# Graph attention on one core: separate PSUM banks for high and low products, checks moved ahead of the first low part

### What is the reference?

```python
# x: 8192 x 256 f32, adj: 8192 x 8192 int32 (0 or 1)
h = relu(layernorm(x))
H = h @ W_fc + b_fc                          # 8192 x 256
s_src, s_dst = H @ w_att[:256], H @ w_att[256:]
scores = s_src[:, None] + s_dst[None, :] + b_att
scores = where(adj > 0, scores, -1e9)
out = x + softmax(scores, axis=1) @ H
```

### What does the change do?

High and low products get banks of their own: `low_acc` takes the four banks that were `turn_acc` and `side_acc`. In a row tile of the ring all 64 high products come first and then all 64 low ones. The epilogue starts behind the high products, adds the high sum divided by the sum of e to the base (one operation more), and adds the low sum at its end. In the first three row tiles the high products of four tiles go ahead of their low ones. The five operations of the check stand ahead of the first low part, and the minima that they need are found together with the maximum. The product for the mean of g stands behind the maximum's broadcast, and ScalarE makes its rows. At the start, the weights are loaded from ScalarE's queue, SyncE waits for the first group of x before it loads the others, ScalarE stores the first tiles of g ahead of the centring of group 1, and there are 44 idle turns on TensorE in the place of 40, and 12 new ones behind the first group's turns. A copy of `s_dst` goes to the branch that isn't taken.

```diff
-EARLY_PIECES = [(1, 2), (2, 4), (4, 8)]
+HIGH_FIRST = 4

...
-WARM_FIRST, WARM_EXTREMES, WARM_PARTS = 40, 4, 8
-EPI_STEPS = 7
+WARM_FIRST, WARM_SECOND = 44, 12
+EPI_STEPS = 8
...
-        least = sb("least", [P, 2])
+        least = sb("least", [P, 2, 2])

...
         acc = ctx.enter_context(nc.psum_tensor("acc", [P, RING, 512], F32))
-        turn_acc = ctx.enter_context(nc.psum_tensor("turn_acc", [P, 2, 512], F32))
-        side_acc = ctx.enter_context(nc.psum_tensor("side_acc", [P, 2, 512], F32))
+        low_acc = ctx.enter_context(nc.psum_tensor("low_acc", [P, RING, 512], F32))
+        turn_acc, side_acc = low_acc[:, 0:2], low_acc[:, 2:4]
         g_acc = acc
...
         one = ones_n[0:2]
-        spare_early, spare_late = side_acc[:, 1, 0:P], turn_acc[:, 0, 0:P]
-        least_turned, least_all = turn_acc[0:2, 1, 0:P], turn_acc[:, 1, P:P + 2]
+        spare = side_acc[:, 1, 0:P]
+        least_turned, least_all = turn_acc[0:2, 0, 0:2 * P], turn_acc[:, 0, 2 * P:2 * P + 2]
...
+        summed_high = sem("summed_high")

...
             sp.dma_start(g_ext[:, 0:DC, 0:D], x_groups[0][:, 0:DC]).then_inc(x_first_in, 16)
-            sp.dma_start(w_ext[:, :, 0:D], w_fc.rearrange("(k p) d -> p k d", p=P)).then_inc(weights_in, 16)
+            sp.wait_ge(x_in[0], 16)
             for g in range(1, NG):
...
-            idle_turns(spare_early, WARM_FIRST)
+            idle_turns(spare, WARM_FIRST)
             turn_by_tile(0, 0)
+            idle_turns(spare, WARM_SECOND)
             pe.wait_ge(w_ready, 1)
...
+            pe.wait_ge(extremes_ready, 1)
+            nc.tensor.transpose(side_acc[0:1, 0, 0:P], extremes[:, 0:1], ident[:])
+            pe.wait_ge(extremes_ready, 2)
+            nc.tensor.transpose(side_acc[0:1, 0, P:2 * P], extremes[:, 1:2], ident[:]).then_inc(extremes_turned, 1)
+            pe.wait_ge(least_ready, 2)
+            for late_tiles in range(2):
+                mm = nc.tensor.transpose(least_turned[:, late_tiles * P:(late_tiles + 1) * P], least[:, late_tiles], ident[:])
+            mm.then_inc(least_turned_psum, 1)
+            pe.wait_ge(units, 1)
+            pe.wait_ge(max_step, 1)
+            nc.tensor.matmul(max_all, one[0:1], max_row[:], start=True, stop=True).then_inc(max_all_ready, 1)
+
             pe.wait_ge(mean_rows_ready, KH)
...
             mm.then_inc(g_mean_psum, 1)
-
-            pe.wait_ge(extremes_ready, 1)
-            nc.tensor.transpose(side_acc[0:1, 0, 0:P], extremes[:, 0:1], ident[:])
-            idle_turns(spare_late, WARM_EXTREMES)
-            pe.wait_ge(extremes_ready, 2)
-            nc.tensor.transpose(side_acc[0:1, 0, P:2 * P], extremes[:, 1:2], ident[:]).then_inc(extremes_turned, 1)
-            pe.wait_ge(units, 1)
-            pe.wait_ge(max_step, 1)
-            nc.tensor.matmul(max_all, one[0:1], max_row[:], start=True, stop=True).then_inc(max_all_ready, 1)
-
-            pe.wait_ge(least_ready, 1)
-            nc.tensor.transpose(least_turned, least[:], ident[:]).then_inc(least_turned_psum, 1)
-            idle_turns(spare_late, WARM_PARTS)
+            pe.wait_ge(least_step, 2)
+            nc.tensor.matmul(least_all, one, least_diag[:], start=True, stop=True).then_inc(least_all_ready, 1)
...
             def low_product(bank, slot, t):
-                return nc.tensor.matmul(acc[:, bank, 0:D], turned_tile(slot, t), low[:, t], start=False, stop=False)
+                return nc.tensor.matmul(low_acc[:, bank, 0:D], turned_tile(slot, t), low[:, t], start=(t == 0), stop=(t == NT - 1))
...
-            def products(bank, slot, t):
-                if t == 0:
-                    high_product(bank, slot, t)
-                    return low_product(bank, slot, t)
-                low_product(bank, slot, t)
-                return high_product(bank, slot, t)
-
             pe.wait_ge(transposed, FIRST_ROWS * F)
-            pe.wait_ge(hi_ready, 1)
             pe.wait_ge(es_ready, 3)
-            for row in range(FIRST_ROWS):
-                high_product(row, row, 0)
-            pe.wait_ge(lo_dve, 1)
-            for row in range(FIRST_ROWS):
-                low_product(row, row, 0)
-            for first, end in EARLY_PIECES:
-                pe.wait_ge(lo_dve, end)
+            for t in range(HIGH_FIRST):
+                pe.wait_ge(hi_ready, t + 1)
                 for row in range(FIRST_ROWS):
-                    for t in range(first, end):
-                        mm = products(row, row, t)
-                if first == 1:
-                    pe.wait_ge(least_step, 2)
-                    nc.tensor.matmul(least_all, one, least_diag[:], start=True, stop=True).then_inc(least_all_ready, 1)
+                    high_product(row, row, t)
+            for t in range(HIGH_FIRST):
+                pe.wait_ge(lo_dve, t + 1)
+                for row in range(FIRST_ROWS):
+                    low_product(row, row, t)
+            for t in range(HIGH_FIRST, SHIFT):
+                pe.wait_ge(lo_dve, t + 1)
+                for row in range(FIRST_ROWS):
+                    high_product(row, row, t)
+                    mm = low_product(row, row, t)
             mm.then_inc(early_products, 1)
...
                         for t in range(first, end):
-                            mm = products(row, row, t)
+                            mm_high = high_product(row, row, t)
+                            mm_low = low_product(row, row, t)
                         if end == NT:
-                            mm.then_inc(summed, 1)
+                            mm_high.then_inc(summed_high, 1)
+                            mm_low.then_inc(summed, 1)
...
                     for t in range(NT):
-                        mm = products(bank, slot, t)
+                        mm = high_product(bank, slot, t)
+                    mm.then_inc(summed_high, 1)
+                    for t in range(NT):
+                        mm = low_product(bank, slot, t)
                     mm.then_inc(summed, 1)
+                pe.wait_ge(g_mean_ready, 1)
                 for i in range(FIRST_ROWS, RING):
...
             act.dma_start(g_ext[:, DC:GT, 0:D], x_groups[0][:, DC:GT]).then_inc(x_in[0], 16)
+            act.dma_start(w_ext[:, :, 0:D], w_fc.rearrange("(k p) d -> p k d", p=P)).then_inc(weights_in, 16)
             act.dma_start(wa_b[:], w_att.partition_broadcast(P)).then_inc(weights_in, 16)
...
             deviation(1)
+            stored_g(0, 0)
             for n in range(DC, GT):
                 centre(1, 1, n)
-            stored_g(0, 0)
             turned_half(1, 1, 0)
...
             group(NG - 3, 1, deviated=False)
-            group(NG - 2, 0, centred=False, deviated=False)
+            turned_y(NG - 1, 1)
+            stored_g(NG - 2, 0)
             act.preload_act_table(ACT.Exp)
+            stored_g(NG - 2, 1)
+            act.wait_ge(y_sum_step, 1)
+            for h in range(KH):
+                nc.scalar.activation(mean_rows[:, h], ones_n[:], ACT.Copy, scale=y_sum[:, h:h + 1]).then_inc(mean_rows_ready, 1)
             stored_g(NG - 1, 0)
-            act.wait_ge(extremes_ready, 2)
+            act.wait_ge(least_ready, 2)
             stored_g(NG - 1, 1)
...
                 nc.vector.tensor_reduce(y_sum[:], y_sums[:], AX.X, ALU.add).then_inc(y_sum_step, 1)
-                dve.wait_ge(y_sum_step, 1)
-                for h in range(KH):
-                    nc.vector.tensor_scalar(mean_rows[:, h], ones_n[:], y_sum[:, h:h + 1], None, ALU.mult).then_inc(mean_rows_ready, 1)
...
             nc.vector.tensor_reduce(extremes[:, 0:1], g_ext[:, 0:NT - 2, D], AX.X, ALU.max).then_inc(extremes_ready, 1)
+            nc.vector.tensor_reduce(least[:, 0], g_ext[:, 0:NT - 2, D:NE].rearrange("p t c -> p c t"), AX.X, ALU.min).then_inc(least_ready, 1)
             dve.wait_ge(g_psum, NT)
             nc.vector.tensor_reduce(extremes[:, 1:2], g_acc[:, GT - 2:GT, D], AX.X, ALU.max).then_inc(extremes_ready, 1)
+            nc.vector.tensor_reduce(least[:, 1], g_acc[:, GT - 2:GT, D:NE].rearrange("p t c -> p c t"), AX.X, ALU.min).then_inc(least_ready, 1)
             dve.wait_ge(extremes_turned, 1)
             nc.vector.tensor_reduce(max_row[:], side_acc[0:1, 0, 0:2 * P], AX.X, ALU.max).then_inc(max_step, 1)
+            dve.wait_ge(least_turned_psum, 1)
+            nc.vector.tensor_reduce(least_row[:], least_turned, AX.X, ALU.min).then_inc(least_step, 1)
             dve.wait_ge(max_all_ready, 1)
             nc.vector.tensor_scalar(neg_m[:], max_all, -1.0, None, ALU.mult).then_inc(neg_m_ready, 1)
-            dve.wait_ge(g_ready, NT)
-            nc.vector.tensor_reduce(least[:], g_ext[:, :, D:NE].rearrange("p t c -> p c t"), AX.X, ALU.min).then_inc(least_ready, 1)
+            dve.wait_ge(least_step, 1)
+            nc.vector.tensor_scalar(least_diag[:], ident[0:2, 0:2], least_row[:, 0:1], None, ALU.mult).then_inc(least_step, 1)
             dve.wait_ge(bound_step, 3)
...
                 nc.vector.tensor_tensor(shifted, x_res[:, n], b_all[:], ALU.add).then_inc(epi_step, 1)
```

(24 more changed lines are left out.)

### What does the profiler show before the change?

One profiled execution on the slowest core, in us unless ns is written; L12 is line 12 of the kernel. 1 busy time (PEld: TensorE's weight loads), 2 busy tenths in 40 slices (PEclk: granted clock), 3 DMA queues, 4 the chain that ended last, 5 costly groups with the idle time before them and its releaser, 6 DMA issues.

```text
span 994.1 us, 22282 instructions
## 1 busy us (share of the span) xinstructions
PE 981.2 (99%) x8643; PEld 872.7 (88%) x8643; DVE 734.7 (74%) x1369; ACT 87.1 (9%) x214; POOL 139.5 (14%) x262
## 2 busy tenths in 40 slices
PE   7999999999999999999999999999999999999997
PEld 6887888888888888888888888888888888888886
DVE  6998999977787667767786678767776678767611
ACT  5886700000000000000000000000000000000000
POOL 0310012111101111111101111111111110100000
PEclk9999999999999999999999999999999999999999
DMA  9999399999888888988898888988898889850000
GB/s 303 203 214 193 75 217 222 221 220 190 162 179 172 159 165 168 183 160 162 165 185 165 160 164 176 177 160 163 168 183 161 161 164 182 170 124 13 21 11 12
DMA packets 64487, 160.35 MB, mean 161 GB/s; under 512 B 6608, under 2 KB 31568, under 8 KB 64464
## 3 DMA queue, kind: packets, MB, share of 16 engines
q0 software_dynamic: 36864, 134.23, 70.7%
q1 hardware_dynamic: 26896, 25.18, 8.4%
q10 hardware_dynamic: 704, 0.66, 0.3%
HBM read 285.87 MB, written 8.39 MB: 296 GB/s over the span
## 4 chain that ended last, share of the span: by engine, by line
PE 97%; DVE 1%; ACT 1%; DMA 0%; issue 0%; ACTq 0%; DVEq 0%
PE acc L443 45%; PE acc L440 45%; PE acc L387 6%; PE turn_acc L367 1%; DMA g_mem<-x 0%; DVE g_mem L821 0%; ACT y_t L544 0%; PE turn_acc L378 0%; DVE stats L652 0%; PE side_acc L420 0%; ACT std L533 0%; ACTq L269 0%; ACT late L538 0%; ACT g_mem L614 0%; DVE late L841 0%
## 5 line engine op out<-in xcount | busy, mean ns | idle before, releaser
L440 PE MATMUL acc<-g_mem,turned 128*128 128x256 f16 x4096 | 894.3, 273 | 1.1 <-DVE g_mem L821 1.1
L443 PE MATMUL acc<-g_mem,turned 128*128 128x258 f16 x4096 | 894.4, 273 | 0.2 <-DVE g_mem L817 0.2
L443 PEld LDWEIGHTS acc<-g_mem,turned 128*128 128x128 fp8e4 x4096 | 400.7, 98 | 49.9 <-issue 0.4
L440 PEld LDWEIGHTS acc<-g_mem,turned 128*128 128x128 fp8e4 x4096 | 400.6, 98 | 48.7 <-DVE g_mem L821 1.9
L752 DVE TENSOR_SCALAR mask<-raw 128x2048 fp8e4<-128x2048 bf16 x256 | 294.2, 1211 | 0.0
L757 DVE STREAM_TRANSPOSE turned<-mask 128x512 int32<-128x512 int32 x256 | 245.6, 1017 | 0.0
L260 POOL DMA_DIRECT2D raw<-adj x256 | 138.8, 543 | 735.2 <-DVE mask L752 660.5
L829 DVE COPY e_sums<-acc 128x2 f32<-128x2 f32 x64 | 10.1, 158 | 231.4 <-PE acc L443 231.4
L387 PE MATMUL acc<-w_ext,y_t 128*128 128x258 f32 x256 | 60.5, 389 | 1.9 <-ACT y_t L544 1.9
L387 PEld LDWEIGHTS acc<-w_ext,y_t 128*128 128x128 f32 x256 | 48.4, 195 | 9.3 <-DVE w_ext L708 1.5
L841 DVE SCALAR_TENSOR_TENSOR late<-acc,rden,late 128x256 f32<-128x256 f32 x64 | 31.0, 484 | 3.5
(11 more groups left out here) (76 smaller groups left out, 119.8 us busy)
## 6 DMA issues: line engine op xcount, KB each, us to landing
raw<-adj POOLq DMA_DIRECT2D x256, 512.0 KB, 9.2
late<-x SPq DMA_DIRECT2D x64, 128.0 KB, 7.6
out<-late SPq DMA_DIRECT2D x64, 128.0 KB, 6.8
g_mem<-x SPq DMA_DIRECT2D x15, 512.0 KB, 8.8
g_mem<-x ACTq DMA_DIRECT2D x1, 256.0 KB, 4.5
g_mem<-x SPq DMA_DIRECT2D x1, 256.0 KB, 4.2
wa_b<-L_gnn_w_att ACTq DMA_DIRECT2D x1, 256.0 KB, 4.9
w_ext<-L_gnn_W_fc SPq DMA_DIRECT2D x1, 256.0 KB, 5.6
```

Of the source, the lines that this page charges most:

```text
L440: return nc.tensor.matmul(acc[:, bank, 0:D], turned_tile(slot, t), low[:, t], start=False, stop=False)
L443: return nc.tensor.matmul(acc[:, bank, 0:D + 2], turned_tile(slot, t), high_e[:, t], start=(t == 0), stop=(t == NT - 1))
```

### What were the times without the change?

| what | value |
|---|---|
| median of three runs | 994.65 us (994.53 to 995.6) |
| the profiled execution's own time | 995.74 us |
| its span in the profile | 994.1 us |
| TensorE matmul busy | 981.2 us, 99% |
| VectorE busy | 734.7 us, 74% |
| ScalarE busy | 87.1 us, 9% |
| low products, line 440 | 4,096, 273 ns each by the model, 894.3 us |
| high products, line 443 | 4,096, 273 ns each by the model, 894.4 us |

### Did it help?

Faster: a run takes 0.51% less time than it did.

The changed kernel takes 989.64 us (median of four runs, 989.10 to 990.87), the kernel before 994.77 us (994.53 to 995.60) beside it. The ratio is 0.9949 with a 95% interval of 0.9937 to 0.9960: 5.1 us faster.

What follows compares the result with a forecast made beforehand. TensorE was taken to bound the kernel, so only three edges could move: 994.65 - 1.3 (end) - 1.1 (between the stages) - 1.2 (start) = 991.05 us. It predicted 991.1 us, 8 times in 10 between 989.8 and 992.8.

Steps and rivals of the forecast that it cites:

- The middle: Second stage: TensorE's 8,192 products at 0.11 us each stay unchanged, VectorE's additional operation (about 0.48 us per row tile) included.
- The feared 1 ns per product: Second stage, strongest contrary case: ordering by high and low costs 1 ns per product, 8 us, part of about 1,003 us.
- Between the stages: From first stage to second: mean's product moved back, low parts unsplit, ScalarE not standing; the 96.09 us piece starts 1.1 us earlier.
- The end: Behind the last product: high sums ready 7 us earlier put the epilogue's early work under the low products, 1.3 us less.
- The start: First stage's beginning: idle turns hold the clock from 10 to 14 us; of a 1.9 us loss, 1.2 us is won.

### Why was the prediction right in its direction and too small in its size?

The main cause of the measured 5.1 us (994.77 to 989.64 us) is that the stops of the engines between the two stages are gone or shorter, and that the divisions of the last row tile lie under its low products. From the last maximum of the first stage to the first operation behind the last product the time went from 904.27 to 901.46 us (2.8 us), and from there to the end of the span from 5.35 to 3.02 us (2.3 us). The start adds nothing that the runs can tell from zero. The prediction had 1.1, 1.3 and 1.2 us for the three, so its time came out too long because two terms were sized too small by more than the third was too large. Point by point:

- **"The middle", the products of the second stage, stays: right.** TensorE is busy 981.1 us in the place of 981.2, and VectorE's 26 us more busy time (64 added operations of 0.48 us, whose records overlap with the next ones in part) cost nothing. The feared 1 ns per product for products ordered by high and low did not come: a row tile's 64 high products take 7.04 us and its 64 low ones 6.99, together 14.03 as before.
- **Between the stages, forecast 1.1 us: the mechanism was right, the term was mis-sized; it measured 2.8 us.** The prediction took 0.9 us from moving the mean's product behind the maximum; the first product came 1.05 us earlier. It then set the 0.8 us of checks ahead of the first low part (measured 0.8) against low parts that are no longer split and a ScalarE that need not stand at the branch, and put no price on either: 0.2 us was left for both. That is the step that failed. The second piece of products waits for the twelfth low part, and counted from the last maximum that one was ready 2.9 us earlier: 0.3 us as the first low part started earlier in spite of the checks, 1.2 us as eight low parts run at 0.405 us each with nothing between them (16 in 6.48 us), and 1.4 us as VectorE's gap behind the eighth, in which it waited for ScalarE, is gone. TensorE profits in full only if it has no backlog by then, which is what the twelve high products ahead of the low ones give. The runs: with the earlier maximum and the checks ahead of the low parts put alone into the old kernel, time 992.74 against 994.84 us, the stretch is 1.92 us shorter. With only the write of the decision put back behind the seventh low part of the changed kernel, ScalarE stands 1.89 us, VectorE 1.39 and TensorE 1.27, and the stretch is 1.30 us longer. With no high products ahead in the changed kernel it is 0.92 us longer.
- **The rule of that gap.** From the write of the decision to ScalarE's first operation behind the branch it is 1.39 us before (92.42 to 93.81) and 1.39 us with the late write in the changed kernel (89.19 to 90.58). In the changed kernel the decision is written at 87.40 us, so ScalarE could pass from about 88.8 us (an estimate, 87.40 + 1.39), and its eight early high parts last until about 89.5 us: the cost is hidden. The Trainium skill ("Advanced Engine Details and Errata", Control Flow Timing) puts a compare-and-branch at about 108 ns; the 1.39 us measured here also holds a wait on a semaphore and the load of the decision into a register, so a data-dependent branch must be priced from the trace, not from the branch alone.
- **The end, forecast 1.3 us: right for the chain, but it measured 2.3 us.** The chain of copy, two sums, scaling, reciprocal and base is 1.34 us (988.75 to 990.09) and went under the low products, as forecast. A further 1.0 us was put at nothing: from the issue of the last store to the end of the span it is 3.5 us before and 2.5 us after. With the epilogue waiting for the low sums again, and nothing else undone, the time was 1.7 us longer, and the end was back at 5.24 us: its chain is 1.85 us, with the added operation in it, and the store's part 2.88 us. So the early epilogue brings the chain's part for certain. The store's part follows from when the store starts, as the traces show in the last section: an earlier store misses a packet of instructions that holds up one of the DMA engines.
- **The start, forecast 1.2 us: wrong on the median.** The start's edits alone in the old kernel gave 994.51 against 994.61 us (0.9997, 0.9987 to 1.0007, so up to 1.3 us is not excluded by that run alone), and the changed kernel without its new idle turns took 989.35 us. The step that failed was to read a fall of the clock in one profile as the kernel's habit: with the old start, and only the part between the stages exchanged, the first twelve products with the weights took 2.85 us at a clock of 1.00. The profile of before, with 4.54 us, is one execution in which the clock had fallen. Its own time was 995.74 us, 1.1 us above the median of 994.65 us from which the 1.2 us were taken, so the median did not hold the loss that was to be won back. Beside the run with the start's edits alone the kernel before was executed thirteen times: eight took 994.03 to 994.69 us and five 995.42 to 995.82 us. That the five are executions with such a fall is likely from their time, but none of them has a trace. Besides, the turns can cost: in the changed kernel's profile the 44 turns lasted until 9.34 us, and the first real turn started at 9.17 us, 1.5 us behind the start of the centring of its first two tiles (7.66 us), whereas without the new turns it started at 8.11 us, 0.5 us behind it (7.65 us).
- **The sum.** 0.1 us for the start alone, 2.8 us in the middle and 2.3 us at the end make 5.2 us; measured are 5.1 us. The prediction had 1.2 + 1.1 + 1.3 = 3.6 us: the start's term should not have been there and hid in part that the other two were too small.

### What carries over to other kernels?

Where all engines branch on a value that the kernel computes, write that value earlier than the last independent work of each engine by at least the time from write to first operation (1.39 us here), even at the price of putting its chain ahead of urgent work; in exchange give the bottleneck something that needs none of it, here the high products. Where a result is a sum of two halves, finish the half that the epilogue's scalar chain needs first and in banks of its own, and the chain vanishes under the other half. And before a term is taken from a clock seen in one execution, compare that execution's own time with the median, or take a second profile: the loss may not be in the median at all.

### What did the runs show of the hardware that was not expected?

**The clock at the start differs between executions of one piece of code.** Busy time of two stretches, first the kernel before, then the kernel with the same start and only the part between the stages exchanged:

```profile
12.00:14.00 2.00, 2.00 (x6) 1.53 (x6) 1.50 (x10) 0.65 (x2) 0.00 (x0) 0.50 1.09 356
```

```profile
12.00:14.00 2.00, 1.92 (x9) 1.33 (x7) 1.50 (x10) 0.70 (x2) 0.00 (x0) 1.00 1.10 358
```

The column behind the five engines is the granted clock: 0.50 (1.2 GHz) in one and 1.00 (2.4 GHz) in the other, after the same 40 idle turns, which ended at 7.56 us in the one and 8.30 us in the other (1.66 + 5.90 and 1.66 + 6.64). Just before, TensorE had stood 1.34 us in both, until its first product with the weights at 11.19 and 11.06 us. The end of the first stage moved by 1.2 us with it, 84.48 against 83.29 us. The Trainium skill ("TensorE: Matmul & The Clock Gate", What's actually happening) gives these two levels as the states of the clock and says of its rise at the start of a kernel that the point of transition varies; the rows show the two levels, and a fall that came in one execution of two.

**Idle turns have no fixed length.** The same 44 turns took 6.44, 6.63, 6.89, 7.68 and 7.79 us in five profiles, so a number of them that fits one execution holds up real work in another. With the new order of loads the last maximum started at 82.76 to 82.86 us in the three profiles with the shorter turns, at 82.91 us with 40 turns and none behind them (6.10 us), and at 83.72 and 83.83 us in the two with the longest.

**The last store lands sooner when it misses a packet of instructions.** Time to landing of the last store in the changed kernel, and then in the kernel before:

```profile
DMA to landing us min/median/max: 1.7/1.7/1.7
```

```profile
DMA to landing us min/median/max: 2.6/2.6/2.6
```

The three profiles with the old epilogue have 2.6, 2.8 and 3.1 us, the four with the new one 1.7 each, and the new one made to wait for the low sums 2.0 us, at the same 128 KB. The DMA engines in 40 slices from the issue of that store, first the kernel before (990.6 to 993.2 us), then the changed kernel (985.7 to 988.2 us); a packet is booked in the slice in which it starts:

```profile
DMA  0000000900002699995200010100100000000000
...
q8 instruction: 1, 0.02, 2.5%
```

```profile
DMA  0000000000000399999620000000900000000000
...
q8 instruction: 1, 0.02, 3.5%
```

The 9 that stands alone is one packet of 16 KB in the queue that the profile calls instruction. In all eight traces such a packet starts 2.3 to 2.9 us behind the start of the last product and takes 0.9 to 1.4 us, and the store's first packet starts 0.83 us behind its issue. Before, that is 3.0 us behind the last product, on top of the instruction packet: 120 of the store's 128 packets are over within 0.5 us, and the last eight, an engine's share of 16, follow one by one from the moment the instruction packet ends, until 1.3 us behind the first (1.5 and 1.8 us in the other two profiles with the old epilogue). In the changed kernel the store's packets come 1.75 us behind the last product and are all over in 0.5 us, ahead of the instruction packet. Where the new epilogue waits for the low sums they come 3.5 us behind it, when the instruction packet is nearly over, and take 0.7 us. So 0.8 of the 1.0 us is this meeting. It is read from the order of the packets in eight traces; no run moved the instruction packet by itself, and which engine's instructions it holds is not shown.
